# The last layer's order of steps, its token gathers and scatters in three bf16 parts, and the ending of the last pair in two halves

## The edit

The first pair's rotation is ended by one VectorE addition over queries and keys, and its scores come ahead of one values product; two matmuls that only keep TensorE busy are taken out there. Steps of the sparse branch move between turns; its sine and cosine tables come in two products and two whole copies in place of one product and four part copies. GpSimd splits the tokens and the sparse outputs into three bf16 parts each (`split`), and the gathers and scatters use three bf16 products in place of one in fp32. The scatter of batch 1 is put partly ahead of the last turn, and the last pair is normed, projected, added and stored in two halves of its tokens, the later half first. Cut to its core; the left-out parts are the constants for the tables, semaphore counts and the memsets that the new tables no longer need.

```diff
 FILL = {1: (("values", 4), None, None),
         2: (("values", 5), None, None),
         3: (("values", 6), None, None),
-        4: (("values", 7), None, ("spread", 0)),
-        6: (None, (0, "columns"), None),
+        4: (None, None, ("spread", 0)),
+        6: (("values", 7), (0, "columns"), None),
         7: ((0, "ranks"), None, None),
-        9: (None, ("spread", 1), (0, "gather")),
-        10: ((0, "angles"), (1, "gather"), (1, "angles")),
-        11: ((0, "turns"), None, (0, "q")),
+        8: (None, None, (0, "gather")),
+        9: ((0, "angles"), ("spread", 1), (1, "gather")),
+        10: ((1, "angles"), None, (0, "cosines")),
+        11: ((0, "sines"), None, (0, "q")),
         12: ((0, "k"), ("spread", 2), (0, "slots")),
         13: ((0, "v"), None, ("spread", 3)),
-        15: ((0, "scores"), None, None),
-        16: ((0, "weights"), None, ("spread", 4)),
+        15: (None, None, (0, "scores")),
+        16: (None, (0, "weights"), ("spread", 4)),
         17: ((0, "sums"), None, None),
         18: ((0, "out0"), None, (0, "out1")),
-        19: (None, (0, "dense"), None),
-        20: ((0, "y"), None, ("spread", 5)),
+        19: (None, ("spread", 5), (0, "dense")),
+        20: ((0, "y0"), None, None),
+        21: ((0, "y"), None, None),
         22: (None, None, ("spread", 6)),
         23: (None, None, ("spread", 7))}
...
+        early = wqk0[:].rearrange("p z r -> p (z r)")
+        tparts = [[early[:, 256 * b:256 * b + 256].bitcast(BF16), (sw2[:].rearrange("p j d -> p (j d)"), mbias[:].rearrange("p t k -> p (t k)")[:, 0:256])[b].bitcast(BF16),
+                   (early[:, 512:768], wf1[:].rearrange("p n d -> p (n d)")[:, 0:256])[b].bitcast(BF16)] for b in range(B)]
...
-            for b in range(B):
-
-                sp.wait_ge(S("x_ready"), 2 * 8 + b + 1 - 2)
-                sp.dma_start(out[:, b * T:(b + 1) * T], x[:, b * T:(b + 1) * T]).then_inc(S("stored"), 16)
-            sp.wait_ge(S("stored"), 16 * B)
+            for n, at in enumerate((slice(0, T), slice(T + 256, N), slice(T, T + 256))):
+
+                sp.wait_ge(S("x_ready"), 2 * 7 + n + 1)
+                sp.dma_start(out[:, at], x[:, at]).then_inc(S("stored"), 16)
+            sp.wait_ge(S("stored"), 16 * 3)
...
                     elif s == "gather":
                         pe.wait_ge(S(f"sp_G{b}"), TB - b)
-                        for t in range(TB):
-                            last = mm(PS[:, 7, :], htok[:, b * TB + t, :], OH[b][:, t, :], start=(t == 0), stop=(t == TB - 1))
+                        pe.wait_ge(S("sp_parts"), 4 * (b + 1))
+                        for n, part in enumerate(tparts[b]):
+                            for t in range(TB):
+                                last = mm(PS[:, 7, :], part[:, t * 128:(t + 1) * 128], OH[b].bitcast(BF16)[:, t, 1:1024:2],
+                                          start=(n == 0 and t == 0), stop=(n == 2 and t == TB - 1))
                     elif s == "angles":
                         for t in range(TB):
                             last = mm(PS[0:PLACED, 7, :], tab[:, t * PLACED:(t + 1) * PLACED],
                                       OH[b].bitcast(BF16)[:, t, 1:1024:2], start=(t == 0), stop=(t == TB - 1))
-                    elif s == "turns":
+                    elif s in ("cosines", "sines"):
+                        at = 0 if s == "cosines" else HP
                         for c in range(B):
-                            last = mm(PS[half[c], 7, :], turns[:, 0:64], placed[c])
+                            last = mm(PS[half[c], 7, :], turns[:, at:at + HP], placed[c])
...
-                    elif s == "y":
-                        last = heads_out(0, 7, False, True)
-                    if s != "dense":
+                    elif s in ("y0", "y"):
+                        last = heads_out(0, 7, False, s == "y", *((0, 2) if s == "y0" else (2, 4)))
+                    if s not in ("dense", "y0"):
                         last.then_inc(S("last_y" if s == "y" else "sp_product"), 1)
 
-                def heads_out(b, bank, start, stop):
+                spare = ring_banks("turn", NS - 2).start
+
+                def heads_out(b, bank, start, stop, first=0, end=4):
 
                     pe.wait_ge(S("sp_taken"), made(0, "out1"))
                     pe.wait_ge(S("sp_masks"), 4 * (b + 1))
-                    for q in range(4):
-                        last = mm(PS[:, bank, :], spz[b][:, q, :], GT[b][q], start=(start and q == 0), stop=(stop and q == 3))
+                    pe.wait_ge(S("sp_parts"), 4 * (B + b + 1))
+                    for q in range(first, end):
+                        for n, part in enumerate(tparts[b]):
+                            last = mm(PS[:, bank, :], part[:, q * 128:(q + 1) * 128], exact(GT[b][q]),
+                                      start=(start and q == 0 and n == 0), stop=(stop and q == 3 and n == 2))
...
                 values(1, 7)
+                pe.wait_ge(S("d_swap"), 4)
+                scores(0)
                 pe.wait_ge(S("sp_htok"), 1)
                 values(0, 6)
-                keep_clock(3, 512, 512)
-                pe.wait_ge(S("d_swap"), 4)
-                scores(0)
                 ln_spread(7, 1)
...
+                    if n == NS - 1:
+                        pe.wait_ge(S("d_exps"), 2 * tiles_done(NS - 2))
+                        heads_out(1, spare, True, False, 0, 2)
                     turn(n)
                     filler(fill(n, 1))
                     if n > 0:
                     filler(fill(n, 2))
                     if n % 3 == 1 and n // 3 + 2 < PAIRS:
                         prepare(n // 3 + 2)
-                spare = ring_banks("turn", NS - 2).start
-                pe.wait_ge(S("d_exps"), 2 * tiles_done(NS - 2))
-                heads_out(1, spare, True, False)
+                heads_out(1, spare, False, False, 2, 4)
                 pe.wait_ge(S("d_normed"), PAIRS - 1)
                 for q in range(3):
                     mm(PS[:, spare, :], wod[:, q, :], AVT[:, 1, q, :], start=False, stop=False)
+                def last_rows(at):
+
+                    mm(PS[:, spare, at], wod[:, 3, :], AVT[:, 1, 3, at], start=False).then_inc(S("last_y"), 1)
+
+                pe.wait_ge(S("d_normed"), PAIRS)
+                last_rows(slice(256, 512))
                 weigh(NS - 1)
-                pe.wait_ge(S("d_normed"), PAIRS)
-                mm(PS[:, spare, :], wod[:, 3, :], AVT[:, 1, 3, :], start=False).then_inc(S("last_y"), 1)
+                pe.wait_ge(S("d_normed"), PAIRS + 1)
+                pe.wait_ge(S("x_ready"), 2 * 8)
+                last_rows(slice(0, 256))
...
                 values(2, 2, 6)
+                values(3, 3, 7)
                 exps(0)
-                values(3, 3, 7)
...
-                    first = QK[0][:, 0, :]
+                    both = QK[0]
+                    first = both[:, 0, :]
+                    dve.wait_ge(S("d_raw"), 1)
+                    v.tensor_tensor(first, first, C3("ropec"), ALU.mult).then_inc(S("d_first"), 1)
                     dve.wait_ge(S("pool_set"), POOL_SET["last"])
                     dve.wait_ge(S("d_swapped"), 1)
                     for j in range(4):
                         v.scalar_tensor_tensor(SW[0][64 * (j % 2):64 * (j % 2) + ROT, j // 2, :], PS[32 * j:32 * j + 32, 2, :],
                                                HP ** -0.5 if j < 2 else 1.0, C3("ropes", 0, 32), ALU.mult,
                                                ALU.mult).then_inc(S("d_swap"), 1)
-                    dve.wait_ge(S("d_raw"), 1)
-                    v.tensor_tensor(first, first, C3("ropec"), ALU.mult).then_inc(S("d_first"), 1)
                     dve.wait_ge(S("d_first"), 1)
                     dve.wait_ge(S("d_swap"), 4)
-                    v.tensor_tensor(first, first, SW[0][:, 0, :], ALU.add).then_inc(S("d_first"), 1)
+                    dve.wait_ge(S("d_roped"), 1)
+                    v.tensor_tensor(both, both, SW[0][:], ALU.add).then_inc(S("d_first"), 1)
...
-                    if r < PAIRS - 1:
-                        v.tensor_tensor(AVT[:, b, q, :], AVT[:, b, q, :], PS[:, 7, :], ALU.mult).then_inc(S("d_normed"), 1)
-                    else:
-                        dve.wait_ge(S("d_weighed"), 2 * NS)
-                        v.tensor_tensor(AVT[:, b, q, :], sdiff, PS[:, 6, :], ALU.mult).then_inc(S("d_normed"), 1)
+                    v.tensor_tensor(AVT[:, b, q, :], AVT[:, b, q, :], PS[:, 7, :], ALU.mult).then_inc(S("d_normed"), 1)
+
+                def norm_last(at, n):
+
+                    dve.wait_ge(S("d_taken"), PAIRS)
+                    dve.wait_ge(S("d_weighed"), 2 * n)
+                    v.tensor_tensor(AVT[:, 1, 3, at], sdiff[:, at], PS[:, 6, at], ALU.mult).then_inc(S("d_normed"), 1)
...
-                    elif s == "turns":
+                    elif s == "cosines":
                         product()
-                        for c in range(B):
-                            for j in range(2):
```

(124 more changed lines are left out.)

## The computation

```python
def _mosa_branch(X, router_w, wqkv, wo):
    scores = jnp.einsum('bth,hn->bnt', X, router_w)
    _, idx = jax.lax.top_k(scores, k)          # k = 64 tokens a head
    idx = jnp.sort(idx, axis=-1)
    gates = jax.nn.sigmoid(jnp.take_along_axis(scores, idx, axis=-1))
    Xg = jnp.take_along_axis(X[:, None], idx[..., None], axis=2)
    qkv = jnp.einsum('bnkh,hnd->bnkd', Xg, wqkv)
    Q, K, V = jnp.split(qkv, 3, axis=-1)
    Q, K = _rope(Q, pos, N_ROT, BASE), _rope(K, pos, N_ROT, BASE)   # pos = idx
    att = jnp.where(causal, jnp.einsum('bnqd,bnkd->bnqk', Q, K) / 8.0, -jnp.inf)
    AV = jnp.einsum('bnqk,bnkd->bnqd', jax.nn.softmax(att, axis=-1), V) * gates[..., None]
    out = jnp.zeros((b, NH_M, t, HP), X.dtype).at[bi, hi, idx].set(AV)
    return out.transpose(0, 2, 1, 3).reshape(b, t, NH_M * HP) @ wo

def _dense_branch(X, wqkv, wo):                # 8 heads of 64, rope, causal softmax over 512 tokens
    ...
```

## The kernel as it stood

| | before |
|---|---|
| time, median of 3 | 493.73 us |
| the profiled execution: its own time, its span | 496.68 us, 494.9 us |
| PE busy (TensorE matmuls), of the span | 450.1 us, 91% |
| DVE (VectorE), ACT (ScalarE), POOL (GpSimd) busy | 279.7, 220.6, 111.7 us |
| last layer's stretch, 335 to 495 us: PE busy in 335 to 375, and in 375 to 495 | 35.11 of 40, 107.00 of 120 us |
| granted TensorE clock in 415 to 425 and in 425 to 435 us, elsewhere in 335 to 495 us | 0.93, 0.90, 1.00 |
| the chain that ended last: PE, DVE | 67%, 18% of the span |

### One profiled run, no edit

How to read it: one execution, slowest core, us unless ns; L and a number is a source line. 1 busy time by engine, 2 the same in 40 slices (tenths; PEclk the granted TensorE clock), 3 DMA queues, 4 the chain that set the end, 5 groups by cost and what they waited for, 6 DMA issues and landing times.

```text
span 494.9 us, 7761 instructions
## 1 busy us (share of the span) xinstructions
PE 450.1 (91%) x3062; PEld 276.1 (56%) x3067; DVE 279.7 (57%) x588; ACT 220.6 (45%) x442; POOL 111.7 (23%) x98
## 2 busy tenths in 40 slices
PE   5999999989999899987999999989889989899986
PEld 3634443566765544776655775864345544666452
DVE  2665684486555565786235663544467753465561
ACT  3145656334102354454243325532378755467360
POOL 1300000230101103543000006000255551493300
PEclk9999999999998999999999999999999999899999
DMA  8800000270000000000000002000011111111000
GB/s 281 362 2 1 2 1 0 64 265 2 0 1 0 1 0 2 1 1 1 1 0 0 1 2 85 1 1 0 1 21 23 22 23 19 27 23 23 1 21 23
DMA packets 5493, 16.17 MB, mean 33 GB/s; under 512 B 1489, under 2 KB 2386, under 8 KB 4946
## 3 DMA queue, kind: packets, MB, share of 16 engines
q1 hardware_dynamic: 5458, 15.68, 10.3%
HBM read 13.06 MB, written 0.52 MB: 27 GB/s over the span
## 4 chain that ended last, share of the span: by engine, by line
PE 67%; DVE 18%; issue 6%; ACT 4%; POOL 3%; DMA 1%; SPq 0%; DVEq 0%; ACTq 0%; POOLq 0%
PE PS L537 57%; PE PS L1175 2%; PE PS L802 2%; DVE mxd L2200 2%; DVE mx L1762 2%; DVE wmoe L1755 2%; POOL rstd L2403 2%; PE PS L569 2%; ACT wmoe L1596 1%; DVE keys L1880 1%; PE PS L630 1%; DMA cols<-cols_dram 1%; ACT PT L1429 1%; DVE PS L2193 1%; POOL wmoe L2433 1%
## 5 line engine op out<-in xcount | busy, mean ns | idle before, releaser
L2403 POOL TENSOR_TENSOR rstd<-veps,mhalf 128x4 f32<-128x4 f32 x16 | 16.4, 1035 | 242.2 <-DVE veps L1700 242.2
L537 PE MATMUL PS<-PTB,keys 128*64 128x128 f32 (+3 forms) x384 | 41.2, 377 | 0.0
L1596 ACT ACTIVATE wmoe<-PS,mxd 128x512 f32<-128x512 f32 (+3 forms) x64 | 33.2, 534 | 4.7 <-DVE mxd L2200 4.5
L1880 DVE TENSOR_REDUCE keys<-PS 128x9 f32<-128x693 f32 x32 | 26.5, 872 | 8.6 <-PE PS L537 8.6
L1608 ACT COPY PTB<-PS 128x768 f32<-128x768 f32 (+1 forms) x24 | 20.9, 873 | 23.2 <-PE PS L1175 23.0
L537 PE MATMUL PS<-cst 128*128 128x512 f32 (+2 forms) x66 | 30.0, 566 | 0.4 <-DVE x L1720 0.4
L1374 ACT ACTIVATE sq<-PS 128x512 f32<-128x512 f32 x16 | 9.6, 598 | 44.3 <-PE PS L537 44.3
L537 PE MATMUL PS<-va,PT 128*128 128x72 f32 (+2 forms) x224 | 28.4, 277 | 1.0 <-ACT PT L1429 1.0
L537 PEld LDWEIGHTS PS<-PTB,keys 128*64 128x64 f32 (+2 forms) x384 | 20.8, 145 | 14.5 <-issue 11.6
L537 PEld LDWEIGHTS PS<-va,PT 128*128 128x128 f32 (+1 forms) x224 | 26.4, 191 | 3.0 <-ACT PT L1429 2.0
L537 PE MATMUL PS<-keys,PTB 32*128 32x231 f32 (+2 forms) x448 | 27.1, 327 | 0.3 <-DVE wmoe L1776 0.3
(11 more groups left out here) (349 smaller groups left out, 937.8 us busy)
## 6 DMA issues: line engine op xcount, KB each, us to landing
wmoe<-w_dram SPq DMA_DIRECT2D x2, 2048.0 KB, 11.8
den<-wmoe SPq DMA_DIRECT2D x28, 64.0 KB, 2.3
wa<-wa_dram SPq DMA_DIRECT2D x4, 256.0 KB, 13.4
wlate<-ew_dram SPq DMA_DIRECT2D x2, 512.0 KB, 5.3
wd<-wd_dram SPq DMA_DIRECT2D x1, 1024.0 KB, 9.2
wlate<-wm_dram SPq DMA_DIRECT2D x1, 1024.0 KB, 4.8
cst<-const_dram SPq DMA_DIRECT2D x1, 754.5 KB, 7.7
cst<-const_dram SPq DMA_DIRECT2D x1, 551.0 KB, 5.4
```

What stands on the lines that cost most here:

```text
L537: return nc.tensor.matmul(o, l, r, start=start, stop=stop, skip_group_check=True)
L1596: A_(PR[n % 2][:, z, to:to + (t + 1) * 128], PS[:, ring_banks("turn", n).start + z, to:to + (t + 1) * 128], ACT.Exp, bias=mxd[:, n % 2, k, ...
L1880: last = v.tensor_reduce(mxn[:, 2 * half + t, :].rearrange("p (g r) -> p g r", r=32)[:, :, 12:15], PS[:, at:at + NG, t * 256:t * 256 + GK] ...
L2403: g.tensor_tensor(rstd[:, b, :], veps[:, b, :], mhalf[:], ALU.pow).then_inc(S("ln_rstd"), 1)
```

## Forecast, written ahead of the run

The prediction took TensorE as the last layer's limit. It summed start 3, tables 2.3, bf16 products 2.2, scatter half 1 and halved end 0.4 us to about 9 us, took off 2 us, and forecast 486.7 us, range 483 to 491.

## Timing with the edit

New time over old: 0.9762, so faster.

| | before | after |
|---|---|---|
| time, median (lowest to highest) | 493.68 us (493.30 to 495.23, 4 runs) | 481.76 us (480.27 to 483.37, 4 runs) |
| ratio, 95% interval | | 0.9762 [0.9728, 0.9795] |
| the profiled execution: its own time, its span | 496.68, 494.9 us | 481.66, 480.0 us |
| PE busy, of the span | 450.1 us, 91% | 441.9 us, 92% |
| POOL busy | 111.7 us | 122.8 us |

The account below looks back on a forecast made before the run.

Parts of the forecast that it names:

- TensorE as the limit: Last layer: TensorE busy about nine tenths, the rest short stalls, so fewer TensorE microseconds and shorter stalls both reach the end.
- The 2 us taken off: Deduction of 2 us: VectorE's top-k steps and one-hots bunched before later maxima, GpSimd's sixteen new passes between rotations.
- The tables: Sine and cosine tables: two whole copies, one a turn earlier, hide nearly all of TensorE's 2.7 us wait: 2.3 us.
- The bf16 parts: Two gathers, two scatters: twelve bf16 products replace four fp32 ones, 0.4 to 0.8 us each, 2.2 us in all.
- The start: First scores: VectorE ending the rotation and the fillers gone save 3 of 3.6 us.
- The end: Last turns: half the last scatter fills the exponentials' wait, 1 us; halved norming and projecting, less an added half projection, 0.4 us.
- The way to slower: Bunched one-hots, top-k steps and splits cause four or five 2.7 us stalls, ending near 496 us; slower given 0.06.

## Looking back

### Why the direction was right and the size too small

**Main cause.** In the last layer TensorE is the limit, and three parts of the change each took over 3 us off its path. With the rotation and order of the start put back alone, the last layer was 3.2 us longer from the second pair's scores on; with fp32 gathers and scatters put back alone, 3.24 us; with the four part copies of the tables put back alone, 3.4 us up to the sixth pair's scores. That is 9.9 of the 12.8 us by which the last layer shortened (152.40 to 139.58 us, one profile of each kernel); the whole kernel gained 11.9 us, 493.68 to 481.76. The three kernels' whole times, 484.67, 483.28 and 484.01 us, are 2.9, 1.5 and 2.3 us above 481.76, less than their last layers are. The profiles of the last two have 1.8 and 2.5 us less ahead of the last layer, and no run tells whether that is chance.

**TensorE as the limit: right.** The prediction held that fewer TensorE microseconds and shorter waits both reach the end. A delay of 3.2 us at the second pair's scores was still 3.2 us at the seventh's, and 3.15 us of matmul time, counted by starts, came back as 3.24.

**The sum, and where it was short.** The prediction added 3 us for the start, 2.3 for the tables, 2.2 for the bf16 parts and 1.4 for the end, and took 2 us off: 6.9 us, told as 486.7 us with 483 as its lowest. If the parts simply add, the measured terms are 3.2, 3.4, 3.2 and 2.0 us, and the rest of the new order gained 1.0 us where 2 us had been taken off. So of the 5.9 us that were missing in the last layer 3.0 are the 2 us taken off, 1.1 the tables, 1.0 the bf16 parts, 0.6 the end and 0.2 the start. In a second profile of the changed kernel the last layer took 1.6 us more, because one VectorE copy was late there; by that one the rest of the order lost 0.6 us, and the 2 us taken off are still the largest miss, 1.4 us.

**The 2 us taken off: the step furthest out.** They were meant for bunched one-hots and top-k steps and for GpSimd's splits, which were to delay the maxima, the rotations and the scatters. From the second pair's scores to the tables TensorE's waits fell from 2.3 us to 0.6 instead, though VectorE now makes all eight one-hots in a row (386.77 to 391.55 us); and taking the splits away hardly changed the wait for the rotated keys (0.74 us with them, 0.71 without). Some time was lost, but elsewhere: from the sixth pair's first scores to the eighth's, turns 15 to 20, the kernel after takes 2.22 us more. TensorE's waits there rose by 1.56 us, for a reason that lies in the order of steps. The sparse scores moved two slots later and the product with their exponentials one slot, which leaves TensorE 1.7 us of work between them in place of 2.7, and it waits 1.35 us for the exponentials in place of 0.61. The sixth spreading moved right ahead of the dense projection, which now waits 0.70 us for the norming that needs it. The other 0.12 us are a longer wait for dense exponentials, and the remaining 0.66 us mostly that spreading itself, which lay in a later stage before. GpSimd's rotation of the sparse branch was not what held this up: it ended at 426.55 us, and the sparse scores began at 429.80. All this is read from the traces; no run put it back.

**The tables: a step that failed.** The prediction said that two whole copies "should hide nearly all: 2.3 us" of the wait of 2.7 us. The wait fell by 2.1 us, so that much was right. But it priced the wait alone. Before, the granted clock fell to 0.50 right after that wait, and the matmuls behind it ran slow. With the copies put back and the wait filled by matmuls without use, the clock stayed at 1.00 and the last layer was 1.6 us shorter than with the wait left empty, 142.67 against 144.28 us; 1.45 of it lay right behind the wait. The profile before showed the granted clock of 0.93 and 0.90 at just that place; the sum left it out.

**The bf16 parts: mis-sized.** The prediction gave 0.4 to 0.8 us for each of four blocks and took 2.2 us in all, worked out from durations with modelled ends (four bf16 products 1.11 us). By starts twelve take 2.81 us where four fp32 ones took 3.63, 0.8 us a block, the top of its own range, and 3.24 us were measured for four. The Trainium skill (Perfetto Trace Analysis, section Identifying the Most-Contended Engine) says that matmul busy time is no good measure of the distance to roofline, because pipelined instructions look smaller in the trace; here a group looks larger: four bf16 products show 1.07 us, and the next group begins 0.91 us after their start.

**The start: right.** It counted 3 us for the wait and the idle matmuls; 3.2 were measured.

**The end: a little short.** It allowed 1 us for half a scatter ahead of the last turn and 0.4 us for the halves. Without the bf16 gain and that spreading, the last turns and the end gained 2.0 us. The wait of 1.17 us ahead of the last turn's transposes is gone. These last turns were read from the traces; no run put them back.

**The way to slower.** Bunched VectorE steps and splits that delay several turns by 2.7 us each did not happen at all: the longest wait of TensorE in the last layer after is 1.35 us.

### What to carry to other kernels

Price a wait of the limiting engine with what follows it: look at the granted clock behind it, and whether the wait can be filled where it can't be removed. Count pipelined matmuls from start to start, not by their durations. When steps move between slots, count how much work the limiting engine has left between a step and the one that uses its result: here 1.7 us in place of 2.7 turned a wait of 0.61 us into 1.35.

### What the runs showed of the hardware

A VectorE copy between SBUF tensors (128x512 fp32) takes 0.43 us. When it starts while a GpSimd pass of 2.4 us is running, it ends about 0.28 us after that pass: at 449.59 against 449.31 us with the tables put back, 447.71 against 447.43 with the wait filled, 451.59 against 451.31 with the start put back, 447.96 against 447.67 in the second profile of the changed kernel. These four copies began within 0.8 us of the pass's start and took 1.93 to 2.50 us; one in the profile of before, with 0.53 us of the pass left, took 0.82. How late in a pass it starts is settled by tenths of a microsecond, so one kernel has both: its last layer took 139.58 us in one execution, where the copy began 0.10 us before a pass ended and took 0.43, and 141.18 in another. On ScalarE the same copy took 0.64 us beside such a pass. The Trainium skill (SBUF — State Buffer, section SBUF: two separate sides) describes a port pair that VectorE's two-port modes and GpSimd lock against each other for a whole instruction; the trace agrees, by the ends named above, though no run shows in which mode the copy runs.

TensorE's clock fell to one half after an idle stretch of 2.66 us in all three profiles that have that wait empty (before, and twice with the tables put back), and not in the one where matmuls filled it. The Trainium skill (TensorE: Matmul & The Clock Gate, section on the HAM clock gate) says that the slow clock is the default and activity releases it; the trace agrees, with 0.50 behind the idle stretch and 1.00 behind the filled one.
